# A fused attention and mixture-of-experts kernel: queries laid out through a scratch in memory, and the expert weights split beside the first attention units

### Which function is being tuned?

```python
x = x + cross_attention(layernorm(x), ctx, Wq, Wk, Wv, Wo)   # x (16, 256, 128), ctx (16, 64, 128)
x = x + ffn(layernorm(x), centroids, routing_bias, Wfc_r, Wproj_r, Wfc_sh, Wproj_sh)

# cross attention: 16 heads of 8; the mask is all ones and is not used
scores = einsum('bhqd,bhkd->bhqk', q, k) / sqrt(8)
attn = softmax(scores, axis=1)              # over the HEADS, not over the keys
y = einsum('bsd,ed->bse', attn @ v, Wo)

# ffn: 2 shared experts and the 2 best of 8 routed ones, F = 512, exact gelu
raw = einsum('bsd,ed->bse', x, centroids)
top_idx = top_k(sigmoid(raw + routing_bias), 2)
top_w = softmax(sigmoid(raw)[top_idx])
out = x + shared_experts(x) + sum(top_w * expert[top_idx](x))
```

### Which lines change?

The queries are no longer spread by matmuls. The columns of `wq` are put in another order (`wqP`), the high and low parts of the projected q are stored in a scratch in memory (`q_rows`), and four broadcasting loads for each pair bring them back as `qRep`. The keys are still spread by matmuls, now in an order in which a pair's keys are four blocks of 32 partitions, so `kPad` needs 4 copies for a pair instead of 16; those of the first two pairs are made by GpSimd, the others by transfers. The weights come on GpSimd's queue, in five parts. Two parts (6 experts' first matrices) are split before and beside the first unit by GpSimd and ScalarE, a third (4 more) by GpSimd and ScalarE beside the first eight units, and two parts (all ten second matrices) by ScalarE and VectorE beside the first eight units. Half of the q projections (pairs 4 to 7) and the last transposes move between the first two units. The v projection comes behind two q projections. `hid` gets memory of its own. The exponentials' function table is loaded before the units.

```diff
-PROJ_PARTS = ((0, 1), (1, 6), (6, NE))
+WEIGHT_PARTS = ((0, 4), (4, 6), (6, NE), (0, 6), (6, NE))
 LN2_STEPS = 5
 QUARTER = 4
 BASICS, BUILT = 6, 23
-PAD_PARTS = 4 * QUARTER
+PAD_PARTS = QUARTER
...
-        hid = k_flat.bitcast(F32).rearrange("p (c n) -> p c n", c=FC)
+        hid = sb("hid", [P, FC, BANK])
+        q_rows = nc.dram_tensor("q_rows", (PAIRS, QUARTER, 2, DK, QUARTER, 2 * S), F16, kind="Internal").ap()
...
+        select = q_flat[:, 7 * HH * S:7 * HH * S + 2 * QUARTER * P].rearrange("p (l g m) -> p l g m", l=2, g=QUARTER)
+        raw_w = [E_flat[:, 4096:6144].rearrange("p (e n) -> p e n", n=F),
+                 q_flat[:, 6 * HH * S:7 * HH * S].bitcast(F32).rearrange("p (e n) -> p e n", n=F),
+                 hid[:],
+                 xs_flat[:, 10 * D:10 * D + 6 * 2 * F].bitcast(F32).rearrange("p (e n) -> p e n", n=F),
+                 x2_flat[:, 0:4 * 2 * F].bitcast(F32).rearrange("p (e n) -> p e n", n=F)]
...
-            sp.dma_start(wfc_f32, wfc_t).then_inc(wfc_loaded, 16)
-            sp.dma_start(cent[:], cent_t).then_inc(small_loaded, 16)
-            sp.dma_start(bias8[:], rbias).then_inc(small_loaded, 16)
-            for part, (lo, hi) in zip(proj_f32, PROJ_PARTS):
-                sp.dma_start(part, wproj_t[:, lo:hi]).then_inc(wproj_loaded, 16)
...
-                        for i in range(QUARTER):
-                            r = slice(64 * b + 16 * i + DK * odd, 64 * b + 16 * i + DK * odd + DK)
-                            sp.dma_start(kPad[r, j, odd, :, b], kRep[r, pair]).then_inc(kPad_loaded[j], 16)
-
-            sp.wait_ge(masks, BASICS + 2)
-            for side in range(2):
-                sp.wait_ge(spread_out[side], 2)
-            for pair in range(PAIRS):
+                        r = slice(GRP * (2 * b + odd), GRP * (2 * b + odd) + GRP)
+                        sp.dma_start(kPad[r, j, odd, :, b], kRep[r, pair]).then_inc(kPad_loaded[j], 16)
+
+            def store_q(n):
+                for low, done in enumerate((qhi_ready, qlo_ready)):
+                    for j in range(2):
+                        sp.wait_ge(done, 2 * n + j + 1)
+                        sp.dma_start(q_rows[2 * n + j, :, low].rearrange("b d g n -> b (d g) n"), qs[:, j, low]
+                                     ).then_inc(q_stored[j], 16)
+
+            def load_q(n):
+
+                for j in range(2):
+                    pair = 2 * n + j
+                    sp.wait_ge(q_stored[j], 32 * n + 32)
+                    if pair == 6:
+                        sp.wait_ge(low_ready[1], 2)
+                    for i in range(QUARTER):
+                        src = q_rows[pair, i].rearrange("l d g n -> (l d) (g n)").unsqueeze(0)
+                        sp.dma_start(qRep[GRP * i:GRP * i + GRP, pair].rearrange("p g q -> p (g q)"),
+                                     src.broadcast_to([2, 2 * DK, QUARTER * 2 * S])).then_inc(q_loaded[pair], 16)
+
+            sp.dma_start(cent[:], cent_t).then_inc(small_loaded, 16)
+            sp.dma_start(bias8[:], rbias).then_inc(small_loaded, 16)
+            store_q(0)
+            load_q(0)
+            store_q(1)
+            load_q(1)
+            store_q(2)
+            pad_k(2)
+            load_q(2)
+            store_q(3)
+            load_q(3)
+            for pair in range(3, PAIRS):
...
+            def load_weights(i):
+                lo, hi = WEIGHT_PARTS[i]
+                for odd in range(2):
+                    w = (wfc_t, wproj_t)[i // 3][:, lo + odd:hi:2]
+                    pool.dma_start(raw_w[i][:, odd::2], w).then_inc(weights_loaded[i], 16)
+
+            pool.wait_ge(x_loaded[1], 16)
+            for i in range(3):
+                load_weights(i)
...
+            def low_part(part, e):
+                pool.wait_ge(weight_scaled, WEIGHT_PARTS[part][0] + e + 1)
+                pool.wait_ge(high_ready[part], e + 1)
+                g.tensor_tensor(low_w[part][:, e], raw_w[part][:, e], high_w[part][:, e], ALU.subtract
+                                ).then_inc(low_ready[part], 1)
+
+            for side in range(2):
+                pool.wait_ge(spread_out[side], 2)
+            for pair in range(2):
+                for b in range(2):
+                    for odd in range(2):
+                        r = slice(GRP * (2 * b + odd), GRP * (2 * b + odd) + GRP)
+                        g.tensor_copy(kPad[r, pair, odd, :, b], kRep[r, pair]).then_inc(kPad_copied, 1)
+                        pool.wait_ge(kPad_copied, 4 * pair + 2 * b + odd + 1)
+            for part in range(2):
+                pool.wait_ge(weights_loaded[part], 32)
+                for e in range(raw_w[part].shape[1]):
+                    scaled(part, e)
+            pool.wait_ge(q_loaded[0], 64)
+            for part in range(3, 5):
+                load_weights(part)
+            for part in range(2):
+                for e in range(raw_w[part].shape[1]):
+                    low_part(part, e)
+            pool.wait_ge(weights_loaded[2], 32)
...
+                    if n == 0:
+                        scaled(2, k)
+                    if n == 1:
+                        low_part(2, k)
...
+            def highs(part, lo, hi):
+
+                if part > 2:
+                    act.wait_ge(weights_loaded[part], 32)
                 for e in range(lo, hi):
-                    act.wait_ge(wfc_scaled, e + 1)
-                    s.activation(wfcH[:, e], wfc_f32[:, e], ACT.Copy).then_inc(wfcH_ready, 1)
-
-            def high_proj(part):
-                lo, hi = PROJ_PARTS[part]
-                for e in range(lo, hi):
-                    act.wait_ge(proj_scaled, e + 1)
-                    s.activation(wprojH[:, e], proj_f32[part][:, e - lo], ACT.Copy).then_inc(projH_ready, 1)
-
-            def spread_q_out(n):
-                for j in range(2):
-                    act.wait_ge(spread[0], 2 * n + j + 3)
-                    s.activation(qRep[:, 2 * n + j].rearrange("p (h g) q -> p g h q", h=2)[:, 0:2],
-                                 spread_ps[0].rearrange("p g (h q) -> p g h q", h=2), ACT.Copy
-                                 ).then_inc(spread_out[0], 1)
+                    if part < 3:
+                        act.wait_ge(weight_scaled, WEIGHT_PARTS[part][0] + e + 1)
+                    s.activation(high_w[part][:, e], raw_w[part][:, e], ACT.Copy, scale=W_SCALE if part > 2 else 1.0
+                                 ).then_inc(high_ready[part], 1)
...
+            spread_k_out(0)
             first_norm(0, False)
-            spread_k_out(0)
+            spread_k_out(1)
             copy_xnT(0)
             deviation(1)
-            spread_k_out(1)
             first_norm(1, True)
             high_q(0, False)
-            high_w(0, 2)
             deviation(2)
+            copy_xnT(1)
+            first_norm(2, True)
+            high_q(1, True)
+            deviation(3)
+            s.activation(tables[:, 1:2], eps[:], ACT.Exp)
+            for i in range(2):
+                act.wait_ge(v_ready, i + 1)
+                s.activation(V[:, 4 * i:4 * i + 4], v_ps[i], ACT.Copy).then_inc(V_ready, 1)
+            copy_xnT(2)
+            first_norm(3, True)
+            highs(0, 0, 4)
             act.wait_ge(masks, BUILT)
             act.wait_ge(V_ready, 2)
...
+                    if first and k == 0:
+                        high_q(2, True)
+                        copy_xnT(3)
+                        highs(1, 0, 2)
+                        spread_v(0, 0)
+                    if first and k == 1:
+                        high_q(3, True)
+                        spread_v(1, 1)
+                        highs(3, 0, 2)
+                    if first and k == 2:
+                        highs(3, 2, 6)
+                    if second and k == 0:
+                        highs(4, 0, 4)
+                    if second:
+                        highs(2, k, k + 1)
...
+            def lows(part, lo, hi):
+                for e in range(lo, hi):
+                    dve.wait_ge(high_ready[part], e + 1)
+                    v.scalar_tensor_tensor(low_w[part][:, e], raw_w[part][:, e], W_SCALE, high_w[part][:, e],
+                                           ALU.mult, ALU.subtract).then_inc(low_ready[part], 1)
...
-            def spread_q_out(n, sides=(0, 1)):
-                for j in range(2):
-                    for side in sides:
-                        dve.wait_ge(spread[side], 2 * n + j + 3)
-                        v.tensor_copy(qRep[:, 2 * n + j].rearrange("p (h g) q -> p g h q", h=2)[:, 2 * side:2 * side + 2],
-                                      spread_ps[side].rearrange("p g (h q) -> p g h q", h=2)
-                                      ).then_inc(spread_out[side], 1)
-
-            first_stats(0)
-            inverse(0)
-            first_norm()
-
             def spread_k_out(half):
                 dve.wait_ge(spread[1], half + 1)
                 v.tensor_copy(kRep[:, :, half * QUARTER + 2:half * QUARTER + 4].rearrange("p a g s -> p g a s"),
```

(223 more changed lines are left out.)

88 lines of the change are left out of this document (25 added, 63 removed).

### What does the profiler show before the change?

How to read it: one execution, slowest core, us unless ns; L and a number is a source line. 1 busy time by engine, 2 the same in 40 slices (tenths; PEclk the granted TensorE clock), 3 DMA queues, 4 the chain that set the end, 5 groups by cost and what they waited for, 6 DMA issues and landing times.

```text
span 441.6 us, 11740 instructions
## 1 busy us (share of the span) xinstructions
PE 334.3 (76%) x3844; PEld 250.5 (57%) x3845; DVE 327.1 (74%) x639; ACT 280.5 (64%) x523; POOL 291.8 (66%) x293
## 2 busy tenths in 40 slices
PE   4777647766757657697998699959999999999400
PEld 2333325444545446365665376649999898999400
DVE  7896566999999995898577967536767676666357
ACT  3887743434868664555885577927667676776255
POOL 8499866577888789047767775614777777777700
PEclk9999955999999895788998999989999999999955
DMA  8930000000000000001111151122323222322087
GB/s 280 413 64 11 2 3 11 12 11 12 11 12 11 0 1 1 1 25 50 47 43 53 49 156 33 35 75 56 94 79 89 85 71 81 84 85 65 15 313 258
DMA packets 34250, 30.89 MB, mean 70 GB/s; under 512 B 13460, under 2 KB 30487, under 8 KB 33824
## 3 DMA queue, kind: packets, MB, share of 16 engines
q1 hardware_dynamic: 29664, 21.89, 17.0%
q0 software_dynamic: 4544, 8.44, 5.8%
HBM read 17.55 MB, written 12.62 MB: 68 GB/s over the span
## 4 chain that ended last, share of the span: by engine, by line
PE 41%; DVE 24%; issue 14%; POOL 10%; ACT 6%; DMA 3%; POOLq 1%; SPq 1%; DVEq 0%; ACTq 0%
POOL results L479 4%; DVE Mx L853 4%; POOL E L400 3%; PE banks L1453 3%; PE banks L1468 3%; PE banks L1467 3%; PE banks L1454 3%; DVE Z L858 3%; PE banks L1455 3%; PE banks L1384 2%; PE banks L1255 2%; PE banks L1469 2%; DVE E L926 2%; PE banks L1388 2%; PE banks L1386 2%
## 5 line engine op out<-in xcount | busy, mean ns | idle before, releaser
L479 POOL DMA_INDIRECT results<-E,qRep x78 | 86.3, 1106 | 43.9 <-issue 27.8
L469 POOL DMA_INDIRECT gathered<-xs,slot x64 | 66.7, 1043 | 43.9 <-issue 18.6
L400 POOL TENSOR_TENSOR E<-E,rZ 128x1024 f32<-128x1024 f32 x32 | 68.2, 2155 | 24.4 <-DVE rZ L861 24.4
L1143 DVE TENSOR_TENSOR E<-kRep,E 128x512 f16<-128x512 f32 x78 | 54.0, 692 | 37.9 <-ACT E L716 37.9
L714 ACT ACTIVATE kRep<-banks 128x512 f32<-128x512 f32 x78 | 46.9, 601 | 43.6 <-PE banks L1455 24.3
L926 DVE TENSOR_TENSOR E<-kRep,E 128x512 f16<-128x512 f32 x64 | 45.8, 731 | 17.4 <-ACT E L677 16.7
L1384 PE MATMUL banks<-wprojL,E 128*128 128x128 f16 x256 | 48.2, 225 | 13.6 <-DVE E L926 13.6
L604 ACT ACTIVATE E<-banks 128x1024 f32<-128x1024 f32 x32 | 33.2, 1096 | 39.4 <-PE banks L1264 39.4
L676 ACT ACTIVATE kRep<-banks 128x512 f32<-128x512 f32 x64 | 38.7, 605 | 30.0 <-PE banks L1370 24.3
L1467 PE MATMUL banks<-wprojL,E 128*128 x312 | 56.3, 219 | 1.8 <-DVE E L1143 0.9
L1469 PE MATMUL banks<-wprojH,E 128*128 x312 | 55.8, 219 | 0.0
(11 more groups left out here) (203 smaller groups left out, 903.4 us busy)
## 6 DMA issues: line engine op xcount, KB each, us to landing
qRep<-gathered SPq DMA_DIRECT2D x39, 129.0 KB, 2.3
qRep<-results SPq DMA_DIRECT2D x8, 512.0 KB, 7.1
E<-in_wfc_t SPq DMA_DIRECT2D x1, 2560.0 KB, 13.5
X<-in_x SPq DMA_DIRECT2D x4, 512.0 KB, 6.4
kPad<-kRep SPq DMA_DIRECT2D x128, 8.0 KB
out<-X SPq DMA_DIRECT2D x8, 256.0 KB, 4.2
xs<-in_wproj_t SPq DMA_DIRECT2D x1, 1280.0 KB, 14.4
results<-E,qRep POOLq DMA_INDIRECT x78
```

The costliest lines, as they stand in the source:

```text
L400: g.tensor_tensor(heads, heads, rZ[:, k % 2, :].unsqueeze(1).unsqueeze(3).broadcast_to([P, HH // 2, P, 2]), ALU.mult).then_inc(attn_ready, 1)
L469: g.indirect_dma_start(out=gathered, out_offset=bass.IndirectOffsetOnAxis(ap=slot[:, k, i:i + 1], axis=0), in_=xs[:, i, :], in_offset=None ...
L479: g.indirect_dma_start(out=results, out_offset=bass.IndirectOffsetOnAxis(ap=xg[:, k, h, 2 * D:ROW].bitcast(I32), axis=0), in_=yg[:, k, h, ...
```

### How fast was the old version?

| what | value |
|---|---|
| median of 3 runs | 443.94 us (441.89 to 444.05) |
| the profiled execution's own time | 443.32 us |
| its span | 441.6 us |
| mean granted TensorE clock | 0.911 |
| busy share PE, DVE, ACT, POOL | 76%, 74%, 64%, 66% |
| start of the first unit's scores | 53.24 us |

### Did it help?

Change in run time: +11.8%.

The changed kernel takes 494.77 us (median of 10 runs) against 443.69 us before: a ratio of 1.118, with an interval of 1.114 to 1.121. It is 51 us slower. The profiled execution spans 491.4 us against 441.6.

A forecast was written before the change was run, and what follows sets the result against it. The prediction took the serial run-up to attention as the bound, then VectorE as pace-setter. Terms: 23 + 1 - 9 - 2 = 13 us less, giving 431 us, range 424 to 438 with 8 chances in 10.

The forecast's parts named there:

- the price of the loads: Before the first scores: q's store and load through memory, two hops at 2.3 us each, plus about 2 us of issuing.
- gaps that grow among the first units: VectorE's gaps of 3.9 and 2.4 us among the first units stay or grow; 2 us given back in the sum.
- The low parts of the first set: In the run-up on VectorE: low parts of the first q tiles end at about 23 us, as before the change.
- The run-up: Serial stretch before attention: first scores at about 30 us instead of 53.24, 23 us earlier.
- The ten subtractions for the weights: Moved onto VectorE beside the units: with four low_q, 14 times about 0.65 us, or 9 us given back.
- The rival of the prediction: GpSimd's weight loads and low parts delay keys and first normalisation by 15 us: about 446 us; chance of slower 0.06.

### Why was the prediction wrong?

The prediction was 431 us, 13 less than before; measured were 494.8, 51 more.

**The step that failed: the price of the loads.** The prediction priced the store and the load of q at 2.3 us each, from a 129 KB load of gathered rows; the transfers of the later sets got no term, and gaps that grow among the first units got 2 us. Size and queue are alike, the form isn't: the gathered load has the 128 partitions outermost. The first pair's loads took 12.5 us, from 27.0 us to the first scores at 39.5. The new load reads 16 rows of 4 KB twice, with the 2 copies as the outermost dimension, and while such loads run the 16 DMA engines are busy 0.14 of their time at 54 GB/s. At that rate the 1 MB of a set takes 19 us. With each load cut by rows into two of 16 rows, the same bytes ran at a share of 0.58 and 142 GB/s, and the kernel took 456.9 us: **this one property of the loads is 38 of the 51 us, the main cause**. The same cut along the columns, which leaves the 2 copies outermost, took 497.5 us at the old 0.14 and 54 GB/s.

The Trainium skill, "DMA: Bandwidth & Descriptors", Rules for kernel authors, says: "an outermost dim of size c < 16 — e.g. a leading zero-stride broadcast of c copies — confines the whole DMA to at most c engines." The trace comes close to that: a share of 0.14 of 16 engines is 2.2 for loads with 2 outermost, and where mainly stores with 4 outermost ran (24 to 27 us) it was 0.27, or 4.3.

**Why slow loads of later sets stopped the first units.** The prediction saw that the third and fourth sets' low parts (`low_q(2)` and `low_q(3)`) stand in VectorE's program order among the first units (ahead of the maxima of units 2 and 3), and counted only their own length and the exponentials. It left out what the high parts wait for: two places for q, free again only when the set before has been stored, by stores that stand on one queue behind the slow loads. So an input needed for unit 9 held up unit 2. ScalarE waited 38.1 us in all for those stores, and VectorE stood idle for 15.5 and 23.3 us: from the first unit's maximum to the third's the change took 57.1 us where the kernel before took 14.6. Two more waits hang on the same queue. The fourth unit's exponentials waited 11.7 us for the last set's stores, and the seventh unit's scores waited 5.3 us, until 140.8 us, for the fourth pair's keys, whose transfers stand behind all the loads; with loads by rows the seventh unit didn't wait for keys. Between the maxima of units 4 and 5, and of 6 and 7, the change loses 6 us each. With both repairs, loads by rows and four places, the kernel took 447.85 us; with the four places alone 498.0. The loads were the bottleneck, the two places the reason that it reached the units so early.

**What held.** The low parts of the first set ended at 24.2 us (about 23 was said). The run-up did become shorter: the first scores started at 39.5 us instead of 53.2, and at 33.8 us with loads by rows. That is 19 us earlier where 23 was said, so even with good loads the term was 4 us too large; there the scores waited last, for 2.5 us, not for the loads but for ScalarE's copy of v.

**Another term that was too small.** The ten subtractions for the weights were priced at 0.65 us each on VectorE, from q's subtraction. The six beside the first units took 10.9 us and the other four 3.8, 14.7 us in place of 6.5. They are on the engine that sets the pace: with loads by rows, units 3 to 9 still took 50.8 us from maximum to maximum where they took 40.1 before, 10.7 us more, and 11.6 us of the subtractions lie in that stretch. That the subtractions are what makes it longer is not shown, since no run takes them away.

**The sum with loads by rows**, from the maxima's starts: first unit 19.5 us earlier, units 1 to 3 21.4 us longer, units 3 to 9 10.7 us longer, the rest 0.5 us longer: 13.1 us late at unit 16, against 13.6 us in the spans. So a second cause is left behind the loads: the wait of q's copies for stores, 9 us by the run that gives each set places of its own. Even that run is 1.0% slower than before, with 6.2 us of VectorE's idle time in front of the fifth unit's maximum: the fourth unit's exponentials still waited there for the last stores, 14.6 us. What the change takes without that wait wasn't tried.

**The rival of the prediction** was GpSimd, with ten weight loads to issue and six low parts ahead of its first normalisation. It wasn't the cause: GpSimd had copied the keys by 23.4 us and waited 27.7 us, idle, for the first unit's sum. With all the weights issued early the kernel took 489.2 us, 5.6 less.

### What carries over to other kernels?

Price a transfer by a row with the same outermost dimension, not the same bytes: loads with 2 copies outermost ran at 54 GB/s, and the same bytes as plain blocks of 16 rows at 129 to 150 over a set. When a stage moves to a queue, work out the queue's rate for the whole stage and follow each reuse of a buffer through it, since program order lets a late set's store stop an early unit. A wait that the chain puts under a store may belong to what stands in front of it on the queue: cutting the stores gave 5 us, cutting the loads by rows 38.

### What did the runs show of the hardware?

Issuing a transfer isn't of fixed cost. A store of 128 KB took 0.50 us to issue at best and up to 14.96 us behind the slow loads, with the weights' transfers under way beside them; with the weights issued early the longest was 6.35 us. Four stores took 13.4 us to issue behind broadcasting loads and 2.2 behind loads by rows, so slow transfers held up the later issues of their queue. In the change the line of the stores reads (duration in ns as min/median/max, first and last start us):

```profile
L291 SPq DMA_DIRECT2D q_rows<-E x16: 503/2278/14963, 20.4 to 109.2; - x16
```

Plain transfers went no faster than they were issued. The 16 loads by rows of the first set, 64 KB each, were issued in 7.28 us, which is 144 GB/s (an estimate from the issue times), and the rate measured was 142.

The same instruction on VectorE ran at very different speeds. The weights' subtraction, both inputs in SBUF, took 0.63 us at best and 2.61 at most:

```profile
L833 DVE SCALAR_TENSOR_TENSOR wprojL<-xs,wprojH x6: 627/2340/2608, 95.4 to 115.0; 128x512 f16<-128x512 f32 x6
```

The slow ones ran while GpSimd was normalising (95.59 to 100.49 us beside the pair at 95.36 that took 3.15 us together). Two of the same instruction at 135.04 and 148.14 us took 0.63 each; they started 0.17 and 0.16 us ahead of a normalisation. Four normalisations of x took 4.13 us beside GpSimd's scaling of the weights, and 1.11 us at 32.2 us when GpSimd was idle. The Trainium skill, "GPSIMD Engine Reference", Specifications, says that GpSimd shares its SBUF interfaces with VectorE, with contention for VectorE instructions with two SBUF inputs or in a two-port mode; the subtraction's rows agree, the mode of the normalisations isn't in the trace, and no run here takes GpSimd's work away to show it.
